# A conditioned state-space block: the scan's decay factors read from PSUM in steps 7 to 15

**Trace summary.** The page is one execution under the profiler, slowest core; times in us unless marked ns, Lnnn a source line. Parts: engine busy times, 40 slices in busy tenths (PEclk is TensorE's granted clock), DMA queues, the critical chain, the costliest instruction groups (busy, mean ns, idle before and its releaser), DMA issues.

```text
span 664.4 us, 16672 instructions
## 1 busy us (share of the span) xinstructions
PE 628.9 (95%) x4449; PEld 421.5 (63%) x4449; DVE 644.3 (97%) x2116; ACT 542.0 (82%) x1373; POOL 123.2 (19%) x197
## 2 busy tenths in 40 slices
PE   8999999999999999999999999999999999999867
PEld 6666676566667666667666667666666766666423
DVE  6699999999999999999999999999999999999995
ACT  4598988888988888888888888888898888888742
POOL 0122212212211212220221221221221121222000
PEclk9999999999999999999999999999999999999889
DMA  4378678876778877678887777887677987675880
GB/s 149 101 176 216 189 180 205 227 183 175 185 182 213 214 185 193 176 180 199 213 205 180 184 180 184 214 212 196 170 186 176 220 214 193 179 182 158 207 207 16
DMA packets 74089, 123.00 MB, mean 185 GB/s; under 512 B 8336, under 2 KB 20904, under 8 KB 74040
## 3 DMA queue, kind: packets, MB, share of 16 engines
q1 hardware_dynamic: 74048, 122.57, 73.1%
HBM read 109.92 MB, written 12.58 MB: 184 GB/s over the span
## 4 chain that ended last, share of the span: by engine, by line
DVE 80%; issue 8%; PE 5%; ACT 3%; DMA 2%; ACTq 0%; SPq 0%; DVEq 0%
DVE pre L633 52%; DVE h L641 25%; DVE yg L649 3%; ACT xv L839 2%; DMA xv<-xn_scratch 1%; PE pg L338 1%; PE py L559 1%; PE pc L348 1%; ACT zx L800 1%; DMA xn_scratch<-xn 1%; PE pc L364 1%; PE pv L442 0%; PE py L461 0%; PE pv L515 0%; PE pv L384 0%
## 5 line engine op out<-in xcount | busy, mean ns | idle before, releaser
L633 DVE SCALAR_TENSOR_TENSOR pre<-h,ad,xv 128x256 f32<-128x256 f32 x760 | 331.2, 475 | 0.2
L839 ACT ACTIVATE xv<-xv,bc 128x512 f32<-128x512 f32 x380 | 269.8, 749 | 23.9 <-DMA xv<-xn_scratch 23.7
L641 DVE TENSOR_SCALAR h<-pre 128x256 f32<-128x256 f32 x1024 | 248.6, 284 | 0.0
L461 PE MATMUL py<-h,cw 128*32 128x512 f32 x1024 | 137.2, 608 | 7.2 <-DVE h L641 7.2
L348 PEld LDWEIGHTS pc<-diag,xr 128*128 128x128 f32 x992 | 122.7, 192 | 26.9 <-issue 25.2
L348 PE MATMUL pc<-diag,xr 128*128 128x128 f32 x992 | 135.8, 280 | 0.1
L633 DVE SCALAR_TENSOR_TENSOR pre<-h,ad,pv 128x256 f32<-128x256 f32 x264 | 114.3, 473 | 2.8 <-PE pv L428 2.7
L338 PEld LDWEIGHTS pg<-xt,win 128*128 128x128 f32 x512 | 60.2, 193 | 24.5 <-issue 24.5
L1001 POOL TENSOR_SCALAR ad<-th,acol 128x16 f32<-128x16 f32 x32 | 34.0, 1061 | 206.5 <-ACT th L811 166.9
L338 PE MATMUL pg<-xt,win 128*128 128x128 f32 x512 | 65.9, 282 | 0.0
L473 PE MATMUL pg<-wgate,xtb 128*128 128x512 f32 x128 | 63.4, 618 | 0.0
(11 more groups left out here) (103 smaller groups left out, 720.3 us busy)
## 6 DMA issues: line engine op xcount, KB each, us to landing
xv<-xn_scratch SPq DMA_DIRECT2D x380, 256.0 KB, 4.9
xn_scratch<-xn SPq DMA_DIRECT2D x32, 256.0 KB, 2.0
xt<-in_xT SPq DMA_DIRECT2D x32, 128.0 KB, 4.6
xtb<-in_xT SPq DMA_DIRECT2D x32, 128.0 KB, 5.3
out<-fin SPq DMA_DIRECT2D x32, 128.0 KB, 4.9
win<-in_w_in SPq DMA_DIRECT2D x1, 512.0 KB, 3.9
wgate<-in_w_gate SPq DMA_DIRECT2D x1, 512.0 KB, 3.9
wout<-in_w_out SPq DMA_DIRECT2D x1, 512.0 KB, 4.8
```

The source lines that it names most:

```text
L461: mm = pe.matmul(py[k % 2][32 * q:32 * q + 32, :], c_of[:, 128 * r + 32 * q:128 * r + 32 * q + 32], h[:, (4 * r + q) % 8, :], start=False, ...
L633: dve.scalar_tensor_tensor(out=pre[:, half], in0=h[:, (s - 1) % 8, half], scalar=ad[k % 2][:, s:s + 1], in1=v[:, half], op0=ALU.mult, op1= ...
L641: dve.tensor_scalar(h[:, s % 8, half], pre[:, half], -CLIP, CLIP, ALU.max, ALU.min).then_inc(s_h[e], 1)
L839: act.activation(xv[j][:, n, :], xv[j][:, n, :], ACT.Copy, scale=bc[j][:, s:s + 1]).then_inc(s_v, 1)
```

**Timings so far.**

| what | value |
|---|---|
| median of 3 runs | 665.8 us (665.4 to 667.01) |
| profiled execution, its own time | 666.14 us |
| span of its profile | 664.4 us |
| VectorE (DVE) busy | 644.3 us, 97% |
| TensorE (PE) busy | 628.9 us, 95% |
| ScalarE (ACT) busy | 542.0 us, 82% |
| GpSimd (POOL) busy | 123.2 us, 19% |
| chain that ended last: `pre`, line 633 | 52% of the span |
| chain that ended last: clip `h`, line 641 | 25% of the span |
| granted TensorE clock, mean | 0.995 of full speed |

**Reference program.**

```python
xr, gate = split(x @ W_in.T, 2); xr = xr + t_emb[:, None, :]        # x: 8 x 512 x 256, d_inner 512
xc = silu(causal_depthwise_conv4(xr) + b_conv)
xn = layernorm(xc) * ln_g + ln_b
Bm, Cm, dt = split(xn @ W_xproj.T, 3)                               # 16 states each
dt = tanh(dt @ W_dt.T + b_dt) * 0.01
Ad = 1.0 + dt * -tanh(A_log)                                        # decay: one factor per token and state
Bd = Bm * minimum(norm(xn), 1.0)
def step(h, (ad, bd, xt, ct)):                                      # 512 tokens, one after the other
    h = clip(h * ad[:, :, None] + bd[:, :, None] * xt[:, None, :], -10.0, 10.0)   # 8 x 16 x 512
    return h, einsum('bd,bdh->bh', ct, h)
y = scan(step) + D * xn
out = x + y * silu(gate) @ W_out.T
```

**Patch.** After ScalarE has copied the turned y of chunk k-1 out of PSUM, it also copies the 128 x 16 decay factors of chunk k from `ad` into the first 16 columns of the y bank that `gated` has read. For steps 7 to 15 of every chunk but the first, `pre` takes its pointer scalar from there; before step 7 VectorE waits once for the copy.

```diff
+LATE = 7
...
+        s_adp = sem("s_adp")
...
-                dve.scalar_tensor_tensor(out=pre[:, half], in0=h[:, (s - 1) % 8, half], scalar=ad[k % 2][:, s:s + 1],
+                late = s >= LATE and from_chunk(i, k, 1)
+                if late and s == LATE and e == 0:
+                    dve.wait_ge(s_adp, num(i, k))
+                decay = py[(k + 1) % 2] if late else ad[k % 2]
+                dve.scalar_tensor_tensor(out=pre[:, half], in0=h[:, (s - 1) % 8, half], scalar=decay[:, s:s + 1],
                                          in1=v[:, half], op0=ALU.mult, op1=ALU.add).then_inc(s_pre[e], 1)
...
+            def place_decay(i, k):
+                act.wait_ge(s_ygs, num(i, k))
+                act.wait_ge(s_ad, num(i, k, 1, 1))
+                act.activation(py[(k + 1) % 2][:, 0:T], ad[k % 2][:, :], ACT.Copy).then_inc(s_adp, 1)
+
...
                 if c >= 1:
                     y_by_channel(i, k - 1)
+                    place_decay(i, k)
```

**Outcome.** About level: a run takes 0.32% more time than it did.

The changed kernel takes 667.48 us (median of 7 runs, 667.05 to 668.25) against 665.79 us for the kernel before beside it (7 runs, 664.61 to 667.01). The ratio is 1.0032, 95% interval 1.0023 to 1.0041: slower by 1.5 to 2.7 us. By the medians alone the loss is 1.7 us. The span of the profiled execution went from 664.4 to 666.5 us; of the changed kernel the profile shows the longest of its 7 runs.

The account below looks back on a forecast made before the run. The prediction took VectorE, busy 97% of the span, to bound the kernel. It summed 665.8 - 2.5 (pointer read from PSUM) + 0.5 (extra waits) = 663.8 us, range 656 to 669.

Parts of the forecast that it names:

- What bounds the kernel: Whole kernel: VectorE, busy 97% of the span, so every nanosecond of a multiply-add `pre` is on the path.
- A pointer costs about 60 ns: TENSOR_SCALAR on VectorE: a pointer scalar adds about 60 ns, not hidden behind a tensor read from the other memory.
- The step that failed: `pre` of steps 7 to 15: a pointer from PSUM comes about 4.5 ns sooner, as PSUM sources looked 2 to 5 cheaper.
- The term: The 558 changed `pre`: 558 x 4.5 ns = 2.5 us gained by reading the pointer from PSUM.
- The wait on VectorE: One more wait per chunk: 0.42 us after the clips against 0.40 elsewhere, charged 31 x 0.015 = 0.5 us.
- The copy on ScalarE: Added copy per chunk, some 0.2 us, landing about 407.7 us, ahead of step 7 at 409.18: off the path.
- The rival: Changed `pre`: a PSUM pointer takes a second 60 ns trip, 558 x 60 ns = 33 us, making 699 us; slower overall 0.23.
- the 151 ns: TENSOR_SCALAR with immediates: estimated time beyond its stream, taking 2 elements per cycle from SBUF and 1 from PSUM.

**Why the prediction was wrong.**

The main cause: VectorE needs about 4.4 ns longer for a multiply-add whose per-partition scalar (the decay factor, here called the pointer) is read from PSUM than for one that reads it from SBUF, and 558 of these, those of steps 7 to 15, lie on the path that sets the end. 558 x 4.4 ns = 2.5 us, beside 1.7 us by the medians (667.48 against 665.79 us), 2.1 us by the ratio of 1.0032 (1.5 to 2.7 us by its interval) and 2.1 us by the spans of the two profiled executions. It is shown in three ways. With the copy to PSUM and the wait for it kept, and only the read put back to SBUF, the kernel took 665.37 us against 665.69 for the kernel before. With half of these multiply-adds reading from PSUM, 30 chunks of the scan took 1.1 us more than before, against 2.4 us with all of them. By themselves, with no other engine at work, 16 multiply-adds took 6.49 us with the pointer in PSUM and 6.42 with it in SBUF. Why the read from PSUM takes longer stays open.

The forecast was a gain of 2.0 us, to 663.8 us. The range of 656 to 669 us holds the measured 667.48, but by its width: the reasoning led to the other side of 665.8. Point by point:

- What bounds the kernel: right. VectorE runs the scan without a gap, so a few nanoseconds of one instruction showed in the time of the whole: a chunk grew by 79 ns, which is 18 times the 4.4 ns.
- A pointer costs about 60 ns and does not hide behind a tensor of the other memory: right. With an immediate in its place the 16 multiply-adds took 5.46 us instead of 6.42, 60 ns each, and with one tensor in PSUM 5.39 instead of 6.36, 61 ns each.
- The step that failed: "if a pointer from PSUM comes about 4.5 ns sooner". The rows behind it, 473 against 475 ns and 273 against 278 ns, compare tensors in PSUM with tensors in SBUF; no instruction of the kernel before had a pointer in PSUM. The saving on tensors is real, about 4 ns: 6.36 against 6.42 us for 16 with either tensor in PSUM, and in the kernel before 784 ns from a pair of multiply-adds to its clips with the product in PSUM, against 792 ns with it in SBUF. It does not carry over to the pointer, where the same move costs 4.4 ns; that it would was taken over from the tensors without a measurement. The term was entered as -2.5 us and is +2.5 us: the size is nearly exact, the sign is wrong.
- The wait on VectorE, put at 0.5 us: too high. With the copy and the wait alone the ratio to before is 0.9993 (0.9984 to 1.0002), so both together cost at most 0.13 us, and the first multiply-add behind the wait starts 0.40 us after the clips, as any other does. The 0.42 us at the start of a chunk, from which the price was taken, is not the price of a wait as such; what makes it was not tried.
- The copy on ScalarE off the path: right; it ended 1.5 us or more ahead of the step that reads it, in all 31 chunks.
- The rival, a second trip of 60 ns for a pointer fetched from PSUM and 699 us in all, named the right instruction and the right side and was some 14 times too large.

The Trainium skill, page "VectorE: DVE Perf Modes", section "The TRN2 errata — SBUF-src ops pay a fixed extra latency per instruction", gives a VectorE instruction a fixed cost of 58 cycles when it goes from SBUF to SBUF and 120 when it goes from PSUM to SBUF, at 0.96 GHz, 65 ns apart by an estimate from these figures. The runs do not agree for either kind of operand of the multiply-add, and they decide here: a tensor from PSUM took 4 ns less, a pointer 4.4 ns more. What the same page says of fp32 in the section "The perf-mode tier table (the rule you actually need)", that `tensor_scalar` runs at twice the rate of `tensor_tensor` if it reads SBUF, fits the 284 ns of a 256-wide clip beside the 475 ns of a 256-wide multiply-add with its two tensors, of which 60 ns are the pointer: less the 151 ns that the prediction estimates beyond the stream, they are 133 and 264 ns.

**What to carry to other kernels.**

A saving that a trace shows for one operand of an instruction is not a saving for another: here the same move from SBUF to PSUM helped the tensor and hurt the per-partition scalar, each by about 4 ns. Where hundreds of like instructions follow each other without a gap, a few nanoseconds decide, so measure the very form first, alone, in a group long enough to read them; here 16 instructions sufficed. The larger sum in such a scan is the pointer itself, 60 ns of each multiply-add when it runs by itself, not the place it is read from; a scan without it was not tried.

**What was not expected of the hardware.**

- The place of an operand shifts a 256-wide VectorE multiply-add by about 4 ns in either direction, and the shifts add up: pointer and one tensor in PSUM took 6.42 or 6.43 us for 16, what all operands in SBUF took.
- Mean durations of untouched instructions differ from one trace to the next by almost as much as the effect sought: with half of the reads of steps 7 to 15 in PSUM the clip reads 286 ns instead of 284 and the untouched multiply-add 478 instead of 475, while a pair of multiply-adds with pointer and v in SBUF takes 791.8 to 792.1 ns to its clips with the change, with the copy and the wait alone, with half of the reads and before. Distances between starts carried the answer, durations did not.
- With the copy in ScalarE's queue, several of its other rows read some 40 to 50 ns longer: the copy of the row coefficients (`bc`) 197 ns before, 241 with the copy and the wait alone, 246 after. It costs nothing, since the kernel with the copy and the wait alone took no longer than the one before; what it comes from was not tried.
